# Operand splits ahead of the router in a fused MoE, LoRA and masked-mixture kernel

### What is the reference?

```python
x = x + moe(x, cond_8, ...)      # gated MLP: the shared expert and the top 2 of 8, weighted
x = x + lora(x, cond_8, ...)     # linear in x
x = x + mix2(x, cond_8, ...)     # linear in x, weights mixed by cond_8
x = x + mix3(x, cond_8, ...)     # the same again

def _gemma_mlp(x, gate_w, up_w, down_w):      # x (2, 1024, 256), inner size 1024
    g = einsum('bsh,hi->bsi', x, gate_w); u = einsum('bsh,hi->bsi', x, up_w)
    return einsum('bsi,ih->bsh', gelu(g, approximate=True) * u, down_w)

rw = softmax(router_logits); w, sel = top_k(rw, 2); w = w / w.sum(axis=-1, keepdims=True)
```

### What was edited?

DVE's copy and difference for the first gate and up weights and its two differences for the first half of x move ahead of the router's instructions. On ACT the copies of x (both halves of batch 0) move ahead of the router's exponentials. The load of the logits moves from GpSimd's queue to ACT's, between the loads of the first and the second half of x. The warm-up grows from 10 to 14 matmuls. Nothing else changes.

```diff
-WARM_UP = 10
+WARM_UP = 14

  # gpsimd
-            pool.dma_start(logits[:].rearrange("p b e -> p (b e)"),
-                           cond.rearrange("b e -> (b e)").unsqueeze(0).to_broadcast([P, BATCHES * EXPERTS])
-                           ).then_inc(cond_in, 16)

  # scalar
             act.dma_start(x[:, 0, 0, 0:TN], xT[0, 0, :, 0, :]).then_inc(x_first_in[0], 16)
+            act.dma_start(logits[:].rearrange("p b e -> p (b e)"),
+                          cond.rearrange("b e -> (b e)").unsqueeze(0).to_broadcast([P, BATCHES * EXPERTS])
+                          ).then_inc(cond_in, 16)
             act.dma_start(x[:, 0, :, TN:], xT[0, 1]).then_inc(x_in[0][1], 16)
...
             act.activation(table_scratch[:], zeros[:, 0:1], ACT.Exp)
-            act.wait_ge(neg_done, 1)
-            for b in range(BATCHES):
-                act.activation(prob[:, b, :], top[:, b, :], ACT.Exp, bias=neg_max[:, b:b + 1]).then_inc(exp_done, 1)
             for k in range(KT):
                 act.wait_ge(x_first_in[k], 16)
                 act.copy(x_high[:, 0, k, 0:TN], x[:, 0, k, 0:TN]).then_inc(xh_first, 1)
             split_x_high(0, 1)
+            act.wait_ge(neg_done, 1)
+            for b in range(BATCHES):
+                act.activation(prob[:, b, :], top[:, b, :], ACT.Exp, bias=neg_max[:, b:b + 1]).then_inc(exp_done, 1)
             chunk(0, 0, 0, early=True)

  # vector
+            dve.wait_ge(gu_in[0], 16)
+            dve.tensor_copy(gu_high[:, 0, :], gu_raw[:, 0, :]).then_inc(guh_done, 1)
+            split_gate_up(0, 0)
+            for k in range(KT):
+                dve.wait_ge(xh_first, k + 1)
+                dve.tensor_tensor(x_low[:, 0, k, 0:TN], x[:, 0, k, 0:TN], x_high[:, 0, k, 0:TN].bitcast(F32),
+                                  ALU.subtract).then_inc(xl_first, 1)
             dve.wait_ge(cond_in, 16)
             for b in range(BATCHES):
                 dve.max(top[:, b, :], logits[:, b, :]).then_inc(top_done, 1)
...
             dve.tensor_scalar(pick_safe[:], pick[:], float(EXPERTS - 1), None, ALU.min).then_inc(pick_done, 1)
-            dve.wait_ge(gu_in[0], 16)
-            dve.tensor_copy(gu_high[:, 0, :], gu_raw[:, 0, :]).then_inc(guh_done, 1)
-            split_gate_up(0, 0)
-            for k in range(KT):
-                dve.wait_ge(xh_first, k + 1)
-                dve.tensor_tensor(x_low[:, 0, k, 0:TN], x[:, 0, k, 0:TN], x_high[:, 0, k, 0:TN].bitcast(F32),
-                                  ALU.subtract).then_inc(xl_first, 1)
             split_x_low(0, 1)
```

### What does the profiler show before the change?

How to read it: one execution, slowest core, us unless ns; L and a number is a source line. 1 busy time by engine, 2 the same in 40 slices (tenths; PEclk the granted TensorE clock), 3 DMA queues, 4 the chain that set the end, 5 groups by cost and what they waited for, 6 DMA issues and landing times.

```text
span 427.5 us, 6261 instructions
## 1 busy us (share of the span) xinstructions
PE 418.3 (98%) x1862; PEld 345.0 (81%) x1862; DVE 230.9 (54%) x357; ACT 178.8 (42%) x322; POOL 90.9 (21%) x86
## 2 busy tenths in 40 slices
PE   4999999999999999999999999999999999999997
PEld 2888888888888888888888888888888888888885
DVE  3687575566664458645475344435445444454444
ACT  2645434434433355353346344343443344334434
POOL 3206999999950000000001000000000000000000
PEclk8899999999999999999999999999999999999999
DMA  7733243211111121111114121121111111112002
GB/s 175 268 124 148 73 137 134 55 56 37 49 62 37 48 63 37 38 37 37 38 39 136 37 73 37 37 73 38 37 53 58 37 49 61 37 44 67 14 0 98
DMA packets 17227, 28.59 MB, mean 67 GB/s; under 512 B 2096, under 2 KB 8640, under 8 KB 16960
## 3 DMA queue, kind: packets, MB, share of 16 engines
q1 hardware_dynamic: 16384, 26.62, 19.6%
q0 software_dynamic: 416, 1.06, 1.1%
q10 hardware_dynamic: 416, 0.79, 0.5%
HBM read 26.36 MB, written 2.10 MB: 67 GB/s over the span
## 4 chain that ended last, share of the span: by engine, by line
PE 97%; DMA 1%; DVE 1%; issue 0%; ACT 0%; POOLq 0%
PE gate L663 11%; PE gate L665 11%; PE gate L664 11%; PE up L663 11%; PE up L664 11%; PE up L665 11%; PE acc L663 10%; PE acc L665 10%; PE acc L664 10%; DMA logits<-cond 1%; PE acc L706 1%; PE acc L709 1%; PE acc L705 1%; PE up L740 0%; PE gate L740 0%
## 5 line engine op out<-in xcount | busy, mean ns | idle before, releaser
L476 DVE SCALAR_TENSOR_TENSOR hidden<-gelu,pair_weight,up 128x512 f32<-128x512 f32 x96 | 71.7, 747 | 152.0 <-PE up L665 140.4
L338 ACT CAST h_high<-hidden 128x512 fp32r<-128x512 f32 x96 | 59.8, 623 | 121.2 <-DVE hidden L476 121.2
L332 ACT ACTIVATE gelu<-gate 128x512 f32<-128x512 f32 x96 | 57.4, 598 | 101.9 <-PE gate L665 101.8
L483 DVE TENSOR_TENSOR h_low<-hidden,h_high 128x512 fp32r<-128x512 f32 x96 | 75.0, 781 | 22.8 <-ACT h_high L338 21.5
L663 PE MATMUL gate<-x_high,gu_high 128*128 128x512 f32 x192 | 75.4, 393 | 4.7 <-DVE x_low L549 4.7
L665 PE MATMUL gate<-x_high,gu_low 128*128 128x512 f32 x192 | 75.2, 392 | 0.0
L664 PE MATMUL gate<-x_low,gu_high 128*128 128x512 f32 x192 | 75.2, 392 | 0.0
L663 PE MATMUL up<-x_high,gu_high 128*128 128x512 f32 x192 | 75.2, 392 | 0.0
L664 PE MATMUL up<-x_low,gu_high 128*128 128x512 f32 x192 | 75.0, 391 | 0.0
L665 PE MATMUL up<-x_high,gu_low 128*128 128x512 f32 x192 | 75.0, 390 | 0.0
L663 PE MATMUL acc<-h_high,dn_high 128*128 128x512 f32 x192 | 74.8, 390 | 0.0
(11 more groups left out here) (113 smaller groups left out, 323.3 us busy)
## 6 DMA issues: line engine op xcount, KB each, us to landing
gu_raw<-w_gate_up SPq DMA_DIRECT2D x48, 256.0 KB, 2.7
dn_raw<-w_down SPq DMA_DIRECT2D x48, 128.0 KB, 2.0
g<-mix SPq DMA_DIRECT2D x2, 2048.0 KB, 7.9
x<-xT SPq DMA_DIRECT2D x2, 512.0 KB, 10.8
outT<-y POOLq DMA_DIRECT2D x4, 256.0 KB, 3.4
outT<-y SPq DMA_DIRECT2D x4, 256.0 KB, 2.1
x<-xT ACTq DMA_DIRECT2D x1, 512.0 KB, 10.1
m<-mask SPq DMA_DIRECT2D x2, 256.0 KB, 7.2
```

The lines of the kernel that those rows point to most:

```text
L332: act.activation(gelu[:, t, :], gate[t][:], ACT.Gelu_apprx_tanh).then_inc(gelu_done, 1)
L338: act.copy(h_high[:, slot, t, :], hidden[:, t, :]).then_inc(hh_done, 1)
L476: dve.scalar_tensor_tensor(hidden[:, t, :], gelu[:, t, :], pair_weight[:, bass.ds(p, 1)], up[t][:], ALU.mult, ALU.mult).then_inc(h_done, 1)
L483: dve.tensor_tensor(h_low[:, slot, t, :], hidden[:, t, :], h_high[:, slot, t, :].bitcast(F32), ALU.subtract).then_inc(hl_done, 1)
```

### What were the times without the change?

| | before |
|---|---|
| time, median of 3 runs | 428.77 us (428.73 to 428.96) |
| span of the profiled execution | 427.5 us |
| PE busy | 418.3 us, 98% of the span |
| mean granted clock of PE | 0.992 |
| warm-up matmuls, 10, on PE | from 1.27 us, 3.63 us busy |
| loads of the first half of x issued | 0.76 us (k = 0, ACT's queue), 1.21 us (k = 1, SP's queue) |
| load of the second half of x issued | 1.21 us (ACT's queue), lands 10.1 us later |
| logits: issued, first used by DVE | 1.29 us, 6.85 us |
| router's work on DVE ahead of the splits | 6.85 to 7.68 us |
| chain that ended last | PE 97%, DMA 1%, DVE 1% |

### What happened to the run time?

About level: a run takes 0.41% more time than it did.

| | before | after |
|---|---|---|
| time, median of 7 runs each | 428.96 us (428.65 to 430.12) | 431.39 us (430.59 to 431.73) |
| ratio | | 1.0041, 95% interval 1.0027 to 1.0055 |
| span of the profiled execution | 427.5 us | 429.6 us |
| mean granted clock of PE | 0.992 | 0.991 |
| first real matmul | 9.58 us | 6.64 us |

The kernel became slower. The ratio is an estimate with an interval and not the quotient of the two medians, which is 1.0057. This is the timeline of PE in the kernel after: the first and last matmul of the first half of chunk 0, two of the second half, and the first two of chunk 1 (start us, us, engine, line, operation; the bracket is the idle time before).

A forecast was written before the change was run, and what follows sets the result against it. PE was taken to bound the kernel nearly throughout, waiting only at its start. An earlier second half (-0.5 us) and the half clock (+1.8 us) summed to +1.3 us: 430.0 us, range 428.2 to 431.0 us.

The forecast's parts named there:

- PE would start about 3 us earlier: Kernel start: router and logits out of the first matmul's way, PE starts near 6.5 us, first half over by about 9.3.
- The second half of x bounds what follows: Chunk 0's second half: waits for ACT's load and DVE's difference, starts at 14.0 us, 0.5 us earlier than 14.54.
- The gap costs the clock: Before chunk 0's second half: about 4.7 us idle; then 3.4 to 4.6 us of matmuls at half rate lose 1.7 to 2.3 us.
- The sum, +1.3 us: Whole kernel: 0.5 us gained by the earlier second half, 1.8 us lost to the half clock, +1.3 us net.
- But the second half of x doesn't move with it: Batch 0's load of x: ACT still waits for it until 11.35 us, DVE's difference ends at 13.66 us.
- at most half a microsecond for the logits ahead of it: ACT's queue: the logits ahead of the load of x's second half may add up to half a microsecond.
- The strongest way to the other side: Chunk 0: clock survives the later gap, or x's second half lands a microsecond or so earlier; about 427.8 us; faster 0.15.

The follow-up runs named there:

- the kernel with 2.7 us: The changed kernel with the second half of x loaded by SP as its third load instead of on ACT's queue: 429.03 us, ratio 0.9985.

### Why was the prediction right in direction and short in size?

**The main cause.** The kernel is slower because PE, now early with the first half of chunk 0, idles 4.2 us for the second half of x and then runs that half's 12 matmuls at the half clock: 5.26 us for 2.75 us. With matmuls on zeros in that idle time and nothing else altered, the changed kernel took 429.09 us (ratio to the kernel before 0.9996) for 431.39 us (1.0041). In the kernel before, the half clock fell on the first half of the chunk, while the second half of x was still under way or being split, and delayed PE by 0.9 us at most. And the idle time is that long because of where the small loads went: with the logits left on GpSimd's queue and all else changed, it took 425.80 us, ratio 0.993 (0.9905 to 0.9956), while with the logits' move kept and the router's work put back ahead of the splits it took 429.12 us, ratio 1.0001. Neither part alone makes it slower; together they do. The longer warm-up was in both of these kernels.

- *PE would start about 3 us earlier, near 6.5 us, with a full clock, and end the first half at 9.3 us.* Right within half a microsecond or so: 6.64 us, granted clock 1.00, and the last matmul of the half starts at 9.48 us and ends at 9.87 us. The warm-up, though, reached to 6.6 us and not to the 5.5 us that the prediction gave it, since its matmuls started 0.43 us apart at first, so PE went from it straight into the first matmul.
- *The second half of x bounds what follows, which starts near 14.0 us, 0.5 us earlier than before.* Right for this kernel, 14.11 us, 0.43 us earlier, but partly by luck: it rests on one arrival, 11.35 us, read from one execution (see below).
- *The gap costs the clock, and the half clock falls on the second half; 1.7 to 2.3 us, 1.8 in the sum.* The mechanism was right, the term too small: it measured 2.51 us, since the clock was back only after 19.3 us, and so all 12 matmuls ran at half rate. In the kernel before it had come back 4.6 us after the first matmul. The Trainium skill, page "TensorE: Matmul & The Clock Gate", section "What's actually happening", says that the clock has two levels, 1.2 and 2.4 GHz, and that the moment of the change varies from run to run. The traces agree (granted 0.50 or 1.00), and so do the runs: two of the changed kernel with a mean clock of 0.996 took 430.59 and 430.67 us, five with 0.991 or 0.992 took 431.11 to 431.73 us. No row of the kernel before gives the 3.4 us that the prediction took as its lower bound of the time at half rate. The traces show how far the term varies: where the second half lost the clock it took 4.30 to 5.29 us, for 2.86 us at the full rate behind a kept clock, so a loss of 1.4 to 2.4 us; the two shortest, 4.30 and 4.42 us, are from executions with a mean clock of 0.996. A single row of before could not give it closer than to about 1 us.
- *The sum, +1.3 us.* The traces give +2.1 us, the ratio 1.0041 about +1.8 us. The predicted 430.0 us lies 1.4 us below the median, and the upper end of the range, 431.0 us, 0.4 us below it; the ratio times the 428.77 us that the prediction started from, 430.5 us, lies inside the range. The largest part of the shortfall is the half clock: 2.5 us for 1.8 us.
- *"But the second half of x doesn't move with it", with at most half a microsecond for the logits ahead of it.* Here the step failed that mattered most for understanding. I read the arrival at 11.35 us as a fact of the kernel. It is a result of what else is in flight, and varies between executions: x is used at 11.35 us in the trace of the kernel before, at 8.83 and 10.88 us in the changed kernel with the logits left on GpSimd's queue, at 8.77 us with them behind x, at 9.90 us with the LoRA weights held, and at 11.73 to 12.39 us in the five traces with the logits ahead and the LoRA loads early. Against the trace of the kernel before, the changed kernel's 11.75 us is 0.4 us late, as the term had it; but against the changed kernel with the logits left alone, their move, with what it does to the LoRA loads behind them, cost 0.9 to 2.9 us of arrival, and with it the clock. The page "DMA: Bandwidth & Descriptors" of the Trainium skill, section "Queues, rings and completion order", says that on each DMA engine the descriptors of one queue are consumed in ring order, and the engine takes turns between queues. The first of these agrees with the traces: the logits landed 5.1 us after issue ahead of x, and 8.5 us behind it. By the second, a queue beside it can take from x, and the loads of batch 1 on SP's queue could have slowed x down; held back, they didn't (11.73 us), perhaps because they stood behind SP's other loads anyway, which was only argued.
- *The strongest way to the other side: an earlier arrival of x, or a clock that survives, 427.8 us.* Both happen in kernels near this one: the execution with x at 8.83 us took 425.98 us, better than I had given, because arrival and clock go together: an idle stretch of 1.51 or 1.98 us kept the clock in the traces, those of 2.32 us and more lost it, whichever half they stood before.

What stays open: why x arrives at such different times with one kernel, and how much of the delay is the logits' and how much the LoRA pieces'. The LoRA loads were early both with x late (11.75 us, logits ahead of it) and with x early (8.77 us, logits behind it), so they don't do it alone; and holding them back held GpSimd's first instructions too. The kernel before has its loads on the same queues as the changed kernel with the logits left alone, and yet none of its runs comes near the 425.3 us of that one; its fastest took 428.50 us. Even those with a mean clock of 0.999 or 1.0 took 428.86 us or more, though with x at 8.8 us its second half could have started near 12.4 us (9.58 + 2.86, an estimate), 2 us earlier than it did. So its x seems to have come late as a rule, and no run shows why. The longer warm-up was never taken back alone.

### What carries over to other kernels?

Ahead of moving work earlier on the engine that bounds a kernel, ask what it waits for next: an idle stretch that moves behind the moved work can cost its clock where the matmuls are already needed. At a kernel's start a load's arrival is not a constant of that load: tiny loads, issued a little earlier or ahead of it on its queue, went with microseconds of delay here, so the order of all first loads is to be tried apart from the order of the work. And if a gap can't be closed, matmuls on zeros in it are a cheap test of whether the clock is the loss.

### What did the runs show of the hardware?

- With two loads of 0.5 KB each, in 4-byte pieces, issued on GpSimd's queue from 1.30 us, the 16 DMA engines moved 52 to 87 GB/s from 5 to 8 us; with these loads and GpSimd's work behind them held back, 80 GB/s from 5 to 6 us, and then 253 and 407 GB/s.
- An idle stretch of PE of 1.5 or 2.0 us kept the full clock in the traces; 2.3, 2.7, 3.1, 3.5 and 4.2 us lost it, and of the kernel with 2.7 us three of ten runs, whose gaps no trace shows, kept it by their mean clock. In the changed kernel the clock took until 19.3 us to return, 5.2 us after the matmuls had started again; in the other traces that lost it 3.1 to 6.0 us after.
- The granted clock in the records is 1.00 at the very start of the kernel after, although the matmuls run at the half rate. Its stretch from 2.5 to 3.8 us, and two weight loads of the warm-up from its timeline, 0.42 us apart:

```profile
2.50:3.80 1.30, 1.30 (x4) 0.46 (x3) 0.00 (x0) 1.29 (x2) 1.06 (x3) 1.00 0.98 298
```

```profile
2.96 0.15 PEld L726 LDWEIGHTS gate<-zeros 128*128 128x128 bf16 x1 [0.28 <-issue]
...
3.38 0.15 PEld L726 LDWEIGHTS gate<-zeros 128*128 128x128 bf16 x1 [0.27 <-issue]
```

At the full rate matmuls of this size start 0.23 us apart. So ahead of the first recorded change of the clock the distance between starts is the better witness.
